# Attention scores with keys on the partitions, after a rough pass for the row maxima

### What does this kernel compute?

```python
def block(x):                        # x: (4, 512, 256), float32
    x = x + layernorm(attn(layernorm(x)))
    return x + layernorm(ffn(layernorm(x)))

def attn(x):                         # 4 heads of width 64
    q, k, v = to_heads(x @ Wq + bq), to_heads(x @ Wk + bk), to_heads(x @ Wv + bv)
    weights = softmax(einsum('bdsh,bdth->bdst', q, k) / 2, axis=-1)
    feats = einsum('bdst,bdth->bdsh', weights, v)
    return merge_heads(feats) @ Wo + bo

def ffn(x):                          # layernorm; the signs choose one of 64 tiles for each token;
    ...                              # 4 features of that tile get a spline value, added to x
    return x + out
```

### What was edited?

Each of 16 parts `j` now holds two query tiles and two heads. A rough product of the high parts alone gives scores with queries on the partitions; VectorE takes their negated maxima for two heads in one instruction and puts them into two columns of a zeroed tile. TensorE turns that tile, ScalarE copies it to `shiftT`, and a product of ones with `shiftT` puts the shift into the score banks. The full three-part scores are added there with keys on the partitions, and ScalarE takes the exponential of two banks in one instruction without a bias. Its result is already the weight operand of the product with V, so the transposes and their copies are gone. The bias of V is no longer added to V: it goes through Wo once, into a constant row. The copies of V move from VectorE to ScalarE, PSUM is divided anew (two banks for scores, two for rough scores, one for the product with V, three for fills), and the slots of the preparation and of the last two tiles move. The core of the diff:

```diff
--- before.py
+++ after.py
@@ -62,21 +62,34 @@
 PARTS = [(0, 6), (6, NT - 6)]
 SPREAD_FIRST = 3
 BY_POOL = 9
-WARM_UP = 20
-TURN = 4
-WEIGH = 6
-NS, NX = 2, 3
-NP = 5
-
-
-PREP = {"xt0": -12, "xt1": -12, "q0": -10, "k0": -9, "q1": -7, "k1": -5, "va": -4, "vb": -2}
-FIRST_PREP = {"xt0": -12, "xt1": -11, "q0": -10, "k0": -9, "q1": -8, "k1": 0, "va": 1, "vb": 3}
-START = {"low_q": -12, "low_k": -12, "low_v": -8, "low_o": 4, "biases": -12, "table": 0, "route_signs": 0,
-         "slope_signs": 1, "route": 1, "high_o": 3}
+WARM_UP = 6
+KEEP_WARM = 2
+NJ = 2 * NU // 8
+M_LEAD = 9
+T_LEAD = 5
+PV_LAG = 6
+NX = 3
+NE = 3
+
+
+
+PREP = {"xt0": -23, "xt1": -22, "q0": -19, "k0": -17, "q1": -14, "k1": -12, "va": -11, "vb": -10}
+SECOND_PREP = {"xt0": -15, "xt1": -15, "q0": -13, "k0": -12, "q1": -10, "k1": -9, "va": -8, "vb": -8}
+FIRST_PREP = {"xt0": -12, "xt1": -11, "q0": -10, "k0": -10, "q1": -8, "k1": -7, "va": -4, "vb": -3}
+
+def prep(b):
+    return (FIRST_PREP, SECOND_PREP)[b] if b < 2 else PREP
+START = {"low_q": -12, "low_k": -12, "low_v": -6, "low_o": 4, "biases": -12, "table": 0, "route_signs": 0,
+         "slope_signs": 1, "route": 1, "high_o": 3, "bv_wide": 2}
...
 def base_slot(j):
 
-    n, size = GROUPS[j]
-    return (n + size) * H - 1 + WEIGH
+    n, _ = GROUPS[j]
+    return 8 * (n // 2) + 7 + PV_LAG + (4 if n == NT - 1 else 0)
 
...
+    fills = [(UB * b + at, name, b) for b in range(NB) for name, at in prep(b).items()]
+    fills += [(4 * j - T_LEAD, "mt", j) for j in range(NJ)] + [(5, "co", 0)]
...
-def on_dve(g):
-
-    return g % 16 in (3, 7, 11)
+def part_of(j):
+
+    return j // 4, j % 4 // 2, j % 2
 
...
-        probs = sb("probs", [P, NP, SEQ])
-        probsT = sb("probsT", [P, NP, SEQ])
-        nmax = sb("nmax", [P, 8])
-        rsum = sb("rsum", [P, 2, H])
+        E = sb("E", [P, NE, 2, 2, SEQ])
+        nmx = sb("nmx", [P, 2, 2, P])
+        ones_r = sb("ones_r", [P, P], F32R)
+        shiftT = sb("shiftT", [P, 2, 2, P], F32R)
+        rsum = sb("rsum", [P, 2, 4])
         feats = sb("feats", [P, GT, F])
...
-        put = sb("put", [P, NT, F])
+        put = E[:].rearrange("p a b c t -> p (a b c t)")[:, 0:NT * F].rearrange("p (n f) -> p n f", n=NT)
...
-        psS = [ctx.enter_context(nc.psum_tensor(f"psS{i}", [P, SEQ], F32)) for i in range(NS)]
-        psT = ctx.enter_context(nc.psum_tensor("psT", [P, SEQ], F32))
-        psV = [ctx.enter_context(nc.psum_tensor(f"psV{i}", [P, SEQ], F32)) for i in range(2)]
+        psS = ctx.enter_context(nc.psum_tensor("psS", [P, 2, SEQ], F32))
+        psM = ctx.enter_context(nc.psum_tensor("psM", [P, 2, SEQ], F32))
+        psV = ctx.enter_context(nc.psum_tensor("psV", [P, SEQ], F32))
         psX = [ctx.enter_context(nc.psum_tensor(f"psX{i}", [P, SEQ], F32)) for i in range(NX)]
 
...
 
-            def exp(g):
-                act.wait_ge(max_ready, g + 1)
-                if g >= NP:
-                    act.wait_ge(turned, g - NP + 1)
-                act.activation(probs[:, g % NP, :], psS[g % NS][:], ACT.Exp, bias=nmax[:, g % 8:g % 8 + 1],
-                               scale=1.0).then_inc(probs_ready, 1)
-
-            def copy_turned(g):
-                act.wait_ge(turned, g + 1)
-                if g >= NP:
-                    act.wait_ge(pv_done, g - NP + 1)
-                act.copy(probsT[:, g % NP, :], psT[:]).then_inc(turned_act, 1)
+            def shift_turned(j):
+
+                ps = await_fill("mt", j)
+                act.copy(shiftT[:, j % 2].rearrange("p n q -> p (n q)"), ps[:, 0:2 * P]).then_inc(shift_ready, 1)
+
+            def values(name, t0):
+
+                def step(b):
+                    ps = await_fill(name, b)
+                    act.copy(V[:, b % 2, t0:t0 + 2, :, 0:DH].rearrange("p t h d -> p (t h) d"),
+                             ps[:].rearrange("p (g d) -> p g d", d=DH)).then_inc(v_ready, 1)
+                return step
+
+            def exp(i):
+
+                j, k = i // 2, i % 2
+                act.wait_ge(scores_ready, i + 1)
+                if j >= NE:
+                    act.wait_ge(pv_done, 4 * (j - NE) + 4)
+                act.activation(E[:, j % NE, k].rearrange("p e t -> p (e t)"), psS[:].rearrange("p e t -> p (e t)"),
+                               ACT.Exp).then_inc(probs_ready, 1)
 
             act.dma_start(cst[:], consts).then_inc(consts_loaded, 16)
...
+            act.wait_ge(consts_loaded, 16)
+            act.activation(ones_r[:], ident, ACT.Identity, bias=1.0, scale=0.0)
...
                 for name, i in fills_at(s - 1):
                     if name in copy_out:
                         copy_out[name](i)
-                if 0 <= s < NU:
-                    exp(s)
-                if 0 <= s - TURN < NU and not on_dve(s - TURN):
-                    copy_turned(s - TURN)
+                if 0 <= s < NU and s % 2 == 0:
+                    exp(s // 2)
                 for name, i in steps_at(s):
                     if name == "yn" and i < N_GROUPS - LAST_FEW:
...
@@ -621,38 +652,34 @@
                                              op1=ALU.subtract).then_inc(qk_ready, 1)
                 return step
 
-            def values(name, t0):
-
-                def step(b):
-                    ps = await_fill(name, b)
-                    for t in (t0, t0 + 1):
-                        ins = dve.tensor_tensor(
-                            V[:, b % 2, t, :, 0:DH],
-                            ps[:, (t - t0) * F:(t - t0 + 1) * F].rearrange("p (h d) -> p h d", h=H),
-                            bv_rows[:].rearrange("p (h d) -> p h d", h=H), ALU.add)
-                    ins.then_inc(v_ready, 1)
-                return step
-
-            def row_max(g):
-                dve.wait_ge(scores_ready, g + 1)
-                dve.tensor_reduce(nmax[:, g % 8:g % 8 + 1], psS[g % NS][:], AX.X, ALU.max,
+            def row_max(m):
+
+                j, n = m // 2, m % 2
+                dve.wait_ge(rough_ready, m + 1)
+                dve.tensor_reduce(nmx[:, j % 2, n, n:n + DH + 1:DH], psM[:], AX.X, ALU.max,
                                   negate=True).then_inc(max_ready, 1)
 
-            def copy_turned(g):
-                dve.wait_ge(turned, g + 1)
-                if g >= NP:
-                    dve.wait_ge(pv_done, g - NP + 1)
-                dve.tensor_copy(probsT[:, g % NP, :], psT[:]).then_inc(turned_dve, 1)
-
-            def head_norm(n):
-
-                dve.wait_ge(pv_done, H * n + H)
-                o = psV[n % 2][:, 0:H * (DH + 1)].rearrange("p (h d) -> p h d", h=H)
-                chain(dve.reciprocal(rsum[:, n % 2, :], o[:, :, DH]))
-                at = next(n - n0 for n0, size in GROUPS if n0 <= n < n0 + size)
-                dve.tensor_tensor(feats[:, at, :].rearrange("p (h d) -> p h d", h=H), o[:, :, 0:DH],
-                                  rsum[:, n % 2, :].unsqueeze(2).broadcast_to([P, H, DH]),
+            def head_norm(j):
+
+                dve.wait_ge(pv_done, 4 * j + 4)
+                o = psV[:, 0:4 * (DH + 1)].rearrange("p (u d) -> p u d", u=4)
+                chain(dve.reciprocal(rsum[:, j % 2, :], o[:, :, DH]))
+                p = part_of(j)[2]
+                dve.tensor_tensor(feats[:, :, 2 * DH * p:2 * DH * p + 2 * DH].rearrange("p n (e d) -> p n e d", e=2),
+                                  o[:, :, 0:DH].rearrange("p (n e) d -> p n e d", n=2),
+                                  rsum[:, j % 2, :].rearrange("p (n e) -> p n e", n=2).unsqueeze(3).broadcast_to([P, 2, 2, DH]),
                                   ALU.mult).then_inc(feats_ready, 1)
+
+            def bv_columns():
+
+                dve.wait_ge(bv_loaded, 16)
+                dve.tensor_copy(bv_wide[:], bvT[:].unsqueeze(2).broadcast_to([P, KC, P])).then_inc(bv_wide_ready, 1)
+
+            def output_constant(_):
+
+                ps = await_fill("co", 0)
+                dve.wait_ge(bo_loaded, 16)
+                dve.tensor_tensor(co_rows[:], ps[:, 0:F], bo_rows[:], ALU.add).then_inc(co_ready, 1)
 
             def feats_low(j):
                 size = GROUPS[j][1]
...
                     dve.wait_ge(x1_ready, j)
                 dve.tensor_tensor(attn[:, 0:size, :], ps[:, 0:size * F].rearrange("p (t f) -> p t f", t=size),
-                                  bo_rows[:].unsqueeze(1).broadcast_to([P, size, F]),
+                                  co_rows[:].unsqueeze(1).broadcast_to([P, size, F]),
                                   ALU.add).then_inc(o_copied, 1)
 
...
-                        "vb": values("vb", 2), "ft": feats_low, "o": attn_copy, "key": choose}
+                        "q1": projected_low("q", 1), "k1": projected_low("k", 1), "co": output_constant, "ft": feats_low, "o": attn_copy, "key": choose}
             steps = {"heads": head_norm, "stats": attn_statistics, "residual": residual, "x1_stats": x1_statistics,
                      "picked": picked_features, "extremes": extremes, "x_stats0": x_statistics(0),
```

(211 more changed lines are left out.)

1 line of the change is left out of this document (removed).

### What did one profiled run look like?

How to read it: one execution, slowest core, us unless ns; L and a number is a source line. 1 busy time by engine, 2 the same in 40 slices (tenths; PEclk the granted TensorE clock), 3 DMA queues, 4 the chain that set the end, 5 groups by cost and what they waited for, 6 DMA issues and landing times.

```text
span 240.8 us, 5321 instructions
## 1 busy us (share of the span) xinstructions
PE 185.0 (77%) x2006; PEld 141.7 (59%) x2006; DVE 177.0 (74%) x482; ACT 120.8 (50%) x223; POOL 63.4 (26%) x146
## 2 busy tenths in 40 slices
PE   2699689999899999989999999998969965420000
PEld 2677466687667867777668787766747753210000
DVE  2639954566786477889965897688777788979895
ACT  2524665554557644656675445756647443200390
POOL 0210100000212003623240134036126245360780
PEclk9979999999999999999999999999999996555555
DMA  5941000000000000000000000000000000000027
GB/s 160 240 136 69 1 0 3 0 4 0 3 0 3 0 3 0 3 1 3 3 1 3 1 3 0 4 0 3 0 3 0 3 4 1 0 0 0 0 87 263
DMA packets 5177, 6.06 MB, mean 25 GB/s; under 512 B 2080, under 2 KB 3488, under 8 KB 5152
## 3 DMA queue, kind: packets, MB, share of 16 engines
q1 hardware_dynamic: 4464, 5.56, 7.2%
q10 hardware_dynamic: 688, 0.17, 0.4%
HBM read 3.63 MB, written 2.10 MB: 24 GB/s over the span
## 4 chain that ended last, share of the span: by engine, by line
PE 46%; DVE 23%; ACT 10%; issue 9%; DMA 4%; SPq 3%; POOL 3%; POOLq 1%; ACTq 0%; DVEq 0%
PE psS L1027 10%; PE psT L1045 10%; PE psV L1058 8%; DVE nmax L638 7%; PE psX L930 4%; PE psX L932 4%; PE psX L931 4%; DMA x_in<-in_L_attn_x 4%; ACT probs L511 3%; ACT rows_b L564 3%; ACT probsT L518 3%; DVE x_in L903 2%; PE psX L963 2%; DVE st L697 1%; DVE nsl L728 1%
## 5 line engine op out<-in xcount | busy, mean ns | idle before, releaser
L511 ACT ACTIVATE probs<-psS,nmax 128x512 f32<-128x512 f32 x64 | 44.1, 689 | 59.4 <-DVE nmax L638 59.1
L638 DVE TENSOR_REDUCE nmax<-psS 128x1 f32<-128x512 f32 x64 | 43.7, 685 | 34.8 <-PE psS L1028 23.1
L1045 PE MATMUL psT<-cst,probs 128*128 128x128 f32 x256 | 41.5, 285 | 4.3 <-ACT probsT L518 4.3
L1058 PEld LDWEIGHTS psV<-V,probsT 128*64 128x64 f32 x1024 | 35.2, 137 | 16.1 <-issue 13.7
L1058 PE MATMUL psV<-V,probsT 128*64 128x65 f32 x1024 | 44.1, 228 | 0.0
L518 ACT COPY probsT<-psT 128x512 f32<-128x512 f32 x52 | 30.2, 581 | 5.0 <-PE psT L1045 4.7
L1045 PEld LDWEIGHTS psT<-cst,probs 128*128 128x128 f32 x256 | 26.8, 140 | 9.7 <-issue 5.7
L1027 PE MATMUL psS<-k_lo,q_hi 64*128 64x512 f32 x32 | 15.8, 494 | 8.3 <-ACT probs L511 7.8
L360 POOL TENSOR_SCALAR vt<-mvx 128x4 f32<-128x4 f32 x4 | 0.9, 232 | 57.4 <-DVE mvx L578 57.4
L1028 PE MATMUL psS<-k_lo,q_hi 64*128 64x512 f32 x32 | 15.9, 496 | 0.0
L367 POOL TENSOR_SCALAR vt<-mva 128x2 f32<-128x2 f32 (+1 forms) x9 | 2.1, 238 | 51.8 <-DVE mva L578 51.6
(11 more groups left out here) (161 smaller groups left out, 453.9 us busy)
## 6 DMA issues: line engine op xcount, KB each, us to landing
out_dram<-x_in SPq DMA_DIRECT2D x8, 256.0 KB, 2.4
x_in<-in_L_attn_x SPq DMA_DIRECT2D x3, 512.0 KB, 3.4
x_in<-in_L_attn_x SPq DMA_DIRECT2D x2, 256.0 KB, 3.8
wq<-in_L_attn_Wq SPq DMA_DIRECT2D x1, 256.0 KB, 5.2
wk<-in_L_attn_Wk SPq DMA_DIRECT2D x1, 256.0 KB, 5.6
wv<-in_L_attn_Wv SPq DMA_DIRECT2D x1, 256.0 KB, 5.9
wo<-in_L_attn_Wo SPq DMA_DIRECT2D x1, 256.0 KB, 5.7
cst<-in_shape_constants ACTq DMA_DIRECT2D x1, 160.0 KB, 3.7
```

The costliest lines, as they stand in the source:

```text
L511: act.activation(probs[:, g % NP, :], psS[g % NS][:], ACT.Exp, bias=nmax[:, g % 8:g % 8 + 1], scale=1.0).then_inc(probs_ready, 1)
L638: dve.tensor_reduce(nmax[:, g % 8:g % 8 + 1], psS[g % NS][:], AX.X, ALU.max, negate=True).then_inc(max_ready, 1)
L1045: ins = pe.transpose(psT[:, k * P:(k + 1) * P], probs[:, g % NP, k * P:(k + 1) * P], ident)
L1058: ins = pe.matmul(psV[n % 2][rows, h * (DH + 1):(h + 1) * (DH + 1)], probsT[:, g % NP, k * P + DH * e:k * P + DH * e + DH], V[:, b % 2, k, ...
```

### How fast was the old version?

| what | before |
|---|---|
| time, median of 3 runs | 242.33 us (241.99 to 243.17) |
| time of the profiled execution | 242.59 us |
| its span in the trace | 240.8 us |
| TensorE (PE) busy | 185.0 us, 77% |
| VectorE (DVE) busy | 177.0 us, 74% |
| ScalarE (ACT) busy | 120.8 us, 50% |
| GpSimd (POOL) busy | 63.4 us, 26% |
| longest wait in total | exponential (L511) for the maximum (L638): 59.1 us |
| last scores end, span ends | 181.4 us, 240.8 us |

### What was predicted before the run?

The prediction took TensorE to bound the kernel where the change acts; 17 us gained less 7 us given back (start 2, tail 3, single banks 2) left about 10 to 11 us, so 231.5 us, range 222 to 241 us.

### Did it help?

Change in run time: +1.2%.

| what | before | changed kernel |
|---|---|---|
| time, median | 242.16 us | 244.91 us (244.55 to 245.26, 4 runs) |
| ratio to before | | 1.012, 95% interval 1.006 to 1.018 |
| profiled execution, its span | 242.59 us, 240.8 us | 244.55 us, 242.7 us |

The change is slower by 1.2%; 231.5 us and a gain had been forecast. The first fence is from the page of the changed kernel: busy time, share of the span and instructions of each engine.

What follows compares the result with a forecast made beforehand.

Steps and rivals of the forecast that it cites:

- TensorE loses 13 to 21 us: On TensorE: 41.5 us of transposes removed, less the added rough pairs, shift pairs and transposes of maxima, saves 13 to 21 us.
- Nearly all on the path: On TensorE, which bounds the kernel where the change acts: nearly all of the 13 to 21 us saved shortens the time.
- Waits at single banks: Single PSUM banks for scores and V products add some waits, 2 us given back.
- the rival: Single V bank and rough buffer make TensorE wait for VectorE's queue: 0.35 us at 64 slots, 22 us, 248 us; slower: 0.14.
- Start and tail: First batch passes rough scores, maxima, turning and shift before its first exponential, 2 us; tiles 14 and 15 finish together, 3 us.

### Why was the prediction wrong?

**The main cause.** 231.5 us had been forecast, and the kernel took 244.91. The change traded one piece of TensorE work for another of nearly the same size. From the start of each transpose to the start of the product behind it, at most to its own end, summed over the trace before, the 256 transposes held TensorE for 33.1 us; call this their occupancy. In the changed kernel the rough products hold it for 14.0 us (0.44 us a pair), the turning of the maxima for 5.6, and the score banks with their shift products for 37.7 instead of 28.7 us. That is 28.6 us put in for 33.1 taken out. Idle products (matmuls whose result nothing uses) and the constant row took 6.9 us against 4.5 us of warm-up before, the rest about cancelled, and TensorE's busy time went from 185.0 to 183.0 us. A timeline of the changed kernel (start, duration, engine, line, tiles) shows one round:

```profile
100.30 0.50 PE L1077 MATMUL psS<-shiftT,ones_r 64*128 64x512 f32 x2
100.64 0.28 PE L1085 MATMUL psS<-q_hi,k_lo 64*128 64x256 f32 x2
...
101.22 0.28 PE L1085 MATMUL psS<-q_hi,k_hi 64*128 64x256 f32 x2
101.44 0.69 PE L1104 MATMUL psV<-V,E 128*64 128x65 f32 x16
102.06 0.49 PE L1056 MATMUL psM<-k_hi,q_hi 64*128 64x512 f32 x2
102.48 0.69 PE L1104 MATMUL psV<-V,E 128*64 128x65 f32 x16
```

The shift pair delays the score products by 0.34 us, and the rough pair the next product with V by 0.42 us. That these products are on the path, with the maxima they feed, was measured: without rough products, maxima and their turning the changed kernel took 217.96 us instead of 244.91, and without the shift products as well 215.10. So what the rough pass and the shift cost came to 29.8 us, and all that the rest of the change gained to 27.3 us (242.4 for the kernel before, measured with these runs, less 215.1). The forecast had 22 to 30 us for the cost (20 to 28 for the added products, 2 at the start) and 36.5 for the gain (41.5 for the transposes, less 3 for the tail and 2 for single banks). The cost was 4 us above the middle of its bounds and the gain 9 us short; together that is the miss of 13 us.

**"TensorE loses 13 to 21 us" was the step that failed.** The forecast took the transposes at their busy time, 41.5 us, and the added products mostly at the distance between two starts, 0.24 us. These are different measures. By occupancy the transposes were 33.1 us, and the added products, forecast at 20 to 28 us, 30.3 us. A matmul's duration reaches to its last result, while the next one already runs; in the timeline before, four transposes last 0.66 us but the next product starts 0.59 us after their start, or 0.41 us where a projection follows:

```profile
72.48 0.66 PE L1045 MATMUL psT<-cst,probs 128*128 128x128 f32 x4
72.89 0.48 PE L930 MATMUL psX<-xnT_lo,wq_hi 128*128 128x512 f32 x1
...
102.22 0.66 PE L1045 MATMUL psT<-cst,probs 128*128 128x128 f32 x4
102.81 0.69 PE L1058 MATMUL psV<-V,probsT 128*64 128x65 f32 x16
```

By one measure for both, and with 1.7 us that the score products themselves got cheaper, the sum is 33.1 less 28.6: 4.5 us. Leaving the transposes out of the kernel before lowered TensorE's busy time by 30.3 us. The Trainium skill, page "Perfetto Trace Analysis", section "Identifying the Most-Contended Engine", says that the busy share of matmuls is no good measure of how close a kernel is to roofline, because pipelined matmuls look smaller in a trace. It does not price a group that is taken out; here the busy time of one was larger than its occupancy, 41.5 against 33.1 us.

**"Nearly all on the path" was wrong for what was removed.** Between 72 and 120 us of the trace before, in the loop, TensorE was busy for 45.7 of 48 us, and still the kernel before, without transposes and their copies, gained 11.7 us and not 30: TensorE's waits for the exponentials rose from 7.8 to 24.2 us. A second chain (scores, maximum, exponential, two banks) lay close behind TensorE. The new order does break that chain: no wait of the score products for an exponential is left in the changed kernel. It pays 27 us for the rough pass that this takes.

**Waits at single banks: the rival came true, in part.** The forecast gave all single banks 2 us and named, as the way to end slower, that TensorE would wait for VectorE's queue at the single V bank and the single rough buffer. At the rough buffer the waits came to 0.6 us. At the V bank they came to 6.5 us in 11 places, so the 22 us of that rival were three times too many, and that its 248 us lies near the measured time is luck; with VectorE's normalisation of the heads one slot earlier the kernel took 238.65 us, 6.3 us less and under the time before. A timeline of the changed kernel shows one such place:

```profile
185.77 0.69 DVE L698 TENSOR_TENSOR attn<-psX,co_rows 128x512 f32<-128x512 f32 x1
186.38 0.17 DVE L666 RECIPROCAL rsum<-psV 128x4 f32<-128x4 f32 x1
186.59 0.42 DVE L668 TENSOR_TENSOR feats<-psV,rsum 128x256 f32<-128x256 f32 x1
...
187.16 0.69 PE L1104 MATMUL psV<-V,E 128*64 128x65 f32 x16 [0.62 <-DVE feats L668]
```

The V bank is read behind an addition of 0.69 us for the output projection, and TensorE's next product with V stands still for it. The Trainium skill's "Perfetto Trace Analysis", section "Matmuls", asks that independent groups of matmuls rotate through PSUM banks, so that emptying one overlaps the next group; the trace agrees, with 6.5 us of waits where there is one bank. This does not explain the whole miss: from the loop, between first and last product with V, the change also took waits of 9.1 us (TensorE 5.4 for exponentials and 3.7 for copies of turned probabilities), which the forecast had not credited. In their place stand the 6.5 us, 2.3 for the exponential before the product with V and 1.0 at a projection bank, so TensorE's idle time in the loop is about equal, 9.4 and 9.9 us.

**Start and tail, 2 and 3 us estimated, were both too small.** The first product with V comes 9.8 us later. Without the rough pass it stands 8.0 us earlier again, so the forecast named the right chain (rough scores, maxima, turning, shift) and gave it 2 us where it cost 8. The TensorE time of its products there is 4.8 us. With the V projection moved behind the first scores, TensorE waited 3.0 us for rough maxima, the first scores started 0.3 us earlier, and the time changed by 0.3 us. The tail from the last product with V to the turning of the extremes grew by 6.9 us against an estimate of 3. With the last two tiles as one group it shrank by 1.5 us and the time by 1.8. The remaining 5.5 us were not taken apart. Of the whole growth, 3.4 us is TensorE busy time: in part the output projection of tile 14, which lay before the last product with V and now lies behind it, as the forecast had said, in part the lower clock.

### What carries over to other kernels?

Price what is removed from TensorE and what is added to it by the same measure, from one start to the next; here busy time overstated a group of short matmuls, 41.5 us against 33.1. Even that measure is not the time: the transposes held TensorE for 33.1 us and gave 11.7 us, the rough pass held it for 19.6 and cost 27, the shift products held it for 10.8 and cost 2.9. A loop that is 95% busy on one engine can still have a second chain just behind it, so take the suspected work out alone before building its replacement: here that run gained 11.7 us, and the new order without rough pass and shift 27.3 us, less than the 29.8 us that both cost. Where a PSUM bank has no second one, the operation that empties it belongs at the front of its engine's queue; that one move was worth 6.3 us.

### What did the runs show of the hardware?

The granted TensorE clock fell in another place than before. In the changed kernel TensorE was busy for 1.84 us between 28 and 32 us and waited 1.7 us for the normalised rows of the second batch; in the next 4 us, all busy, the clock was 0.57, mostly the lower of its two levels (1.2 of 2.4 GHz):

```profile
28.00:32.00 4.00, 1.84 (x14) 1.35 (x16) 3.85 (x12) 1.61 (x4) 2.13 (x5) 1.00 0.00 0
32.00:36.00 4.00, 4.00 (x22) 3.07 (x19) 2.77 (x5) 1.99 (x3) 0.00 (x0) 0.57 0.00 2
```

The 256-column score products start 0.21 us apart there and 0.12 us apart elsewhere. In the tail it fell earlier as well: it was 0.53 from 192 to 204 us, against 0.83 in the kernel before. The 256-column products of the output projection again start 0.21 instead of 0.12 us apart. That is 0.09 us for each of 12 products, about 1 us, if none of it is hidden.
